# The four-head attention logits of a graph-attention kernel: folded vectors become the weights, x the moving operand

## The edit

The operands of the logits' matmul change places: u is split into hi and lo (16 values for each of 128 features in a tile) and becomes the weights, x_t is split into hi and lo and moves, 256 columns at a time. The product is a tile of 256 columns with the logits in its rows (the first 8 with u's hi, the next 8 with its lo), so it is copied to SBUF by ACT (`f_rows_out`) and transposed back by two PE transposes (`logits_of`); DVE adds the two halves. x_t of chunk c+2 is loaded, rounded (`x_t_round`, ACT) and its remainder taken (`x_t_rest`, DVE) at v = 15 of chunk c. Memory for it comes from `diag`'s place (`x_t_lo`), `t_hi`'s place (`x_t_hi_rest`), and from `h_full`, which now shares `h_lo`'s four slots; for that, the exp waits for `t_done`, where `h_hi` waited before. The steps of the front stand at other values of v: logits' matmuls 1, transposes 3, `logits_out` 4, `diagonal` 4, `spread` 6, and so on (in chunk 0 later still: 4, 6, 7, 7, 9).

```diff
+            def logits_rows(c):
+                pe.wait_ge(x_t_lo_done, (c + 1) * 2)
+                after(pe, g_lo_done, c * GQ - 1)
+                for ft in range(FT):
+                    parts = u_then_batch[:, ft * 4 * NH:ft * 4 * NH + P]
+                    mm(x_ps[0][:, 0:T], parts, x_t_his(c, ft // 2)[:, ft % 2, :, :], start=ft == 0, stop=False)
+                    last = mm(x_ps[0][:, 0:T], parts, x_t_lo[:, :, ft, :], start=False, stop=ft == FT - 1)
+                last.then_inc(logits_mm, 1)
             def logits_of(c):
-                pe.wait_ge(x_t_in, (c + 1) * CP * 16)
-                after(pe, g_lo_done, c * GQ - 1)
-                for p in range(CP):
-                    for ft in range(FT):
-                        last = mm(x_ps[0][:, p * 2 * NH:(p + 1) * 2 * NH],
-                                  attn_flat[:, p * F + ft * P:p * F + (ft + 1) * P], u[:, ft, :],
-                                  start=ft == 0, stop=ft == FT - 1)
+                pe.wait_ge(f_rows_done, c + 1)
+                for p in range(CP):
+                    part = slice(p * P, (p + 1) * P)
+                    last = transpose(x_ps[0][:, T:2 * T][:, part], f_rows[:, part], ident[:, :])
                 last.then_inc(logits_ps, 1)
...
                     if not last:
-                        if v == 1:
+                        if v == (4 if first else 1):
+                            logits_rows(c + 1)
+                        if v == (6 if first else 3):
                             logits_of(c + 1)
-                        if v == 5:
+                        if v == (9 if first else 6):
                             spread(c + 1)
...
+            def x_t_round(c):
+                act.wait_ge(x_t_in, (c + 1) * CP * 16)
+                act.wait_ge(logits_ps, c)
+                act.activation(x_t_hi[:, :, :, :], x_t_raw[:, 0:2, :, :], copy).then_inc(x_t_hi_done, 1)
+                after(act, o_ps, (c - 2) * CP)
+                act.activation(x_t_hi_rest[:, :, :, :], x_t_raw[:, 2:4, :, :], copy).then_inc(x_t_hi_done, 1)
+
+            def f_rows_out(c):
+                act.wait_ge(logits_mm, c + 1)
+                act.activation(f_rows, x_ps[0][:, 0:T], copy).then_inc(f_rows_done, 1)
...
-                    after(act, h_lo_done, c * TILES + v - 1)
-                    act.activation(h_full[:, v % 2, :], h_ps[v % 2][:, 0:T], exp).then_inc(h_exp, 1)
+                    after(act, t_done, c * TILES + v - LAG)
+                    act.activation(h_full[:, v % RING, :], h_ps[v % 2][:, 0:T], exp).then_inc(h_exp, 1)
...
+            act.wait_ge(x_t_in, CP * 16)
+            for k in range(2):
+                act.activation(x_t_first[:, 2 * k:2 * k + 2, :, :], x_t_raw[:, 2 * k:2 * k + 2, :, :], copy)\
+                    .then_inc(x_t_hi_done, 1)
+            f_rows_out(0)
             act.wait_ge(x_first_in, 32)
             for b in range(CB):
                 act.activation(x_split[:, b, :], x_first[:, b, :], copy).then_inc(x_hi_done, 1)
...
+            def x_t_rest(c):
+                for k in range(2):
+                    dve.wait_ge(x_t_hi_done, c * 2 + k + 1)
+                    tt(x_t_lo[:, :, 2 * k:2 * k + 2, :].rearrange("p a f n -> p f a n"),
+                       x_t_raw[:, 2 * k:2 * k + 2, :, :], x_t_his(c, k).bitcast(F32), ALU.subtract)\
+                        .then_inc(x_t_lo_done, 1)
...
-                        if v == 3:
+                        if v == (7 if first else 4):
                             diagonal(c + 1)
```

More of the change, by code:

```diff
@@ L108, in build @@
             pass
+        with nc.sbuf_tensor("x_t_lo", [P, CP, FT, P], F32R) as x_t_lo:
+            pass
         attn = sb("attn", [P, 2, CP, NH, N])
@@ L126, in build @@
         attn2_t_lo = sb("attn2_t_lo", [P, CP, P], F32R)
+        with nc.sbuf_tensor("x_t_hi_rest", [P, FT // 2, CP, P], F32R) as x_t_hi_rest:
+            pass
         t_hi = sb("t_hi", [P, O], F32R)
@@ L269, in load_x_t, with both_x_t, tail @@
                     .then_inc(x_t_in, 16)
-            def front(c):
+            def both_x_t(c):
                 for p in range(CP):
                     load_x_t(c, p)
-                for b in range(CB):
-                    load_x(c, b)
-            def tail(c):
-                for p in range(CP):
-                    sp.wait_ge(o_elu, c * CP + p + 1)
-                    sp.dma_start(mid[bass.ts(c * CP + p, P), :], o_buf[:, :]).then_inc(mid_out, 16)
+            def tail(c, p):
+                sp.wait_ge(o_elu, c * CP + p + 1)
+                sp.dma_start(mid[bass.ts(c * CP + p, P), :], o_buf[:, :]).then_inc(mid_out, 16)
             def iteration(c, par, first, last):
+                if first:
+                    both_x_t(1)
                 if not last:
-                    front(c + 1)
+                    for b in range(CB):
+                        load_x(c + 1, b)
                 if last:
@@ L292, in iteration @@
                 if not first:
-                    tail(c - 1)
+                    tail(c - 1, 0)
+                if has_second(c):
+                    both_x_t(c + 2)
+                if not first:
+                    tail(c - 1, 1)
             def load_o(c, par):
@@ L372, in spread @@
                 for k in range(2):
-                    last = mm(x_ps[0][:, :], same_batch[:, :], diag[:, k, :, :, :].rearrange("p a h n -> p (a h n)"),
+                    last = mm(x_ps[0][:, :], same_batch, diag[:, k, :, :, :].rearrange("p a h n -> p (a h n)"),
                               start=k == 0, stop=k == 1)
@@ L647, in iteration @@
                         wo_round(v)
-                    else:
+                    if not last and v == (5 if first else 2):
+                        f_rows_out(c + 1)
+                    if not first:
                         if v == 2:
@@ L663, in iteration @@
                             x_round(c + 1, v // 3)
-                        if v == 8:
+                        if first and v == 2:
+                            x_t_round(1)
+                        if v == (11 if first else 9):
                             exps(c + 1)
-                        if v in (13, 14):
-                            attn_t_round(c + 1, v - 13)
+                        if v == (14 if first else 13):
+                            attn_t_round(c + 1, 0)
+                        if v == (15 if first else 14):
+                            attn_t_round(c + 1, 1)
+                        if v == 15 and has_second(c):
+                            x_t_round(c + 2)
                     elif v >= TILES - FT:
@@ L670, in iteration @@
                     act.wait_ge(h_elu, c * TILES + v + 1)
-                    after(act, t_done, c * TILES + v - LAG)
-                    act.activation(h_hi[:, v % RING, :], h_full[:, v % 2, :], copy).then_inc(h_hi_done, 1)
+                    act.activation(h_hi[:, v % RING, :], h_full[:, v % RING, :], copy).then_inc(h_hi_done, 1)
             def weights_round(ft):
@@ L1074, in iteration @@
                     pool.wait_ge(h_hi_done, c * TILES + v + 1)
[L1075 to L1076 removed]
+                    tt(h_lo[:, v % RING, :], h_full[:, v % RING, :], h_hi[:, v % RING, :].bitcast(F32), ALU.subtract)\
+                        .then_inc(h_lo_done, 1)
                     if first and v < 2 * FT:
```

74 lines of the change are left out of this document (50 added, 24 removed).

## The program it belongs to

```python
def gat_heads(x, adj, W, a):                     # W: [H,F,O], a: [H,2O]
    Wh = einsum('bnf,hfo->bhno', x, W)
    f1 = einsum('bhno,ho->bhn', Wh, a[:, :O])
    f2 = einsum('bhno,ho->bhn', Wh, a[:, O:])
    e = f1[..., :, None] + f2[..., None, :]
    e = where(e > 0, e, 0.01 * e)
    e = where(adj > 0, e, -1e9)
    return einsum('bhnm,bhmo->bhno', softmax(e, -1), Wh)

h = elu(gat_heads(x, adj, W_heads, a_heads))     # 4 heads, to [b, n, 2048]
out = elu(gat_heads(h, adj, W_out, a_out))       # 1 head
y = maximum(out @ w1 + b1, 0) @ w2 + b2 + out
return layernorm(x + layernorm(y) * gamma + beta)
```

## The kernel as it stood

| | us |
|---|---|
| median of 3 runs (2168.57 to 2170.19) | 2168.59 |
| profiled execution | 2170.8 |
| its span in the trace | 2169.0 |
| PE busy in it | 2125.0 (98%) |
| DVE busy | 1590.4 (73%) |
| POOL busy | 958.3 (44%) |
| ACT busy | 949.7 (44%) |

### One profiled run, no edit

The page is one execution under the profiler, slowest core; times in us unless marked ns, Lnnn a source line. Parts: engine busy times, 40 slices in busy tenths (PEclk is TensorE's granted clock), DMA queues, the critical chain, the costliest instruction groups (busy, mean ns, idle before and its releaser), DMA issues.

```text
span 2169.0 us, 42902 instructions
## 1 busy us (share of the span) xinstructions
PE 2125.0 (98%) x13860; PEld 1923.6 (89%) x13860; DVE 1590.4 (73%) x3202; ACT 949.7 (44%) x2186; POOL 958.3 (44%) x1015
## 2 busy tenths in 40 slices
PE   5999999999999999999999999999999999999997
PEld 2899999999999999999999999999999988999997
DVE  3867776677777767677677777777777669999998
ACT  2544444444444444444444444444444443434443
POOL 3633333333333333333333333333333337777776
PEclk7999999999999999999999999999999999999999
DMA  8011111111111111111111111111111133333342
GB/s 287 30 40 40 39 39 39 39 39 39 39 39 39 39 39 39 39 39 39 39 40 42 40 39 39 39 39 39 39 39 40 44 108 128 134 126 135 121 140 87
DMA packets 73861, 134.04 MB, mean 62 GB/s; under 512 B 8672, under 2 KB 8800, under 8 KB 73824
## 3 DMA queue, kind: packets, MB, share of 16 engines
q1 hardware_dynamic: 73824, 133.57, 18.4%
HBM read 99.98 MB, written 33.55 MB: 62 GB/s over the span
## 4 chain that ended last, share of the span: by engine, by line
PE 93%; POOL 1%; issue 1%; DVE 1%; ACT 0%; DMA 0%; POOLq 0%; DVEq 0%; SPq 0%; ACTq 0%
PE h_ps L415 11%; PE h_ps L417 11%; PE h_ps L416 11%; PE t_ps L431 11%; PE t_ps L430 11%; PE t_ps L429 11%; PE h_ps L509 3%; PE h_ps L511 2%; PE h_ps L510 2%; PE t_ps L525 2%; PE t_ps L523 2%; PE x_ps L364 2%; PE t_ps L524 2%; PE x_ps L399 1%; PE x_ps L400 1%; PE h_ps L400 1%
## 5 line engine op out<-in xcount | busy, mean ns | idle before, releaser
L1075 POOL TENSOR_TENSOR h_lo<-h_full,h_hi 128x256 fp32r<-128x256 f32 x512 | 391.8, 765 | 1045.5 <-ACT h_hi L672 1036.1
L415 PE MATMUL h_ps<-g_hi,wh_hi 128*128 128x256 f32 x2048 | 587.4, 287 | 1.8 <-DVE h_full L893 1.3
L417 PE MATMUL h_ps<-g_hi,wh_lo 128*128 128x256 f32 x2048 | 578.9, 283 | 0.0
L416 PE MATMUL h_ps<-g_lo,wh_hi 128*128 128x256 f32 x2048 | 578.1, 282 | 0.0
L891 DVE TENSOR_SCALAR h_full<-h_full 128x256 f32<-128x256 f32 x512 | 281.6, 550 | 359.0 <-ACT h_full L643 357.8
L431 PE MATMUL t_ps<-wo_hi,h_lo 128*128 128x512 f32 x1024 | 403.6, 394 | 0.0
L430 PE MATMUL t_ps<-wo_lo,h_hi 128*128 128x512 f32 x1024 | 403.2, 394 | 0.0
L429 PE MATMUL t_ps<-wo_hi,h_hi 128*128 128x512 f32 x1024 | 401.9, 393 | 0.0
L415 PEld LDWEIGHTS h_ps<-g_hi,wh_hi 128*128 128x128 f32 x2048 | 386.7, 189 | 16.9 <-DVE h_full L893 2.4
L416 PEld LDWEIGHTS h_ps<-g_lo,wh_hi 128*128 128x128 f32 x2048 | 385.7, 188 | 13.3
L417 PEld LDWEIGHTS h_ps<-g_hi,wh_lo 128*128 128x128 f32 x2048 | 386.1, 189 | 0.0
(11 more groups left out here) (122 smaller groups left out, 3837.2 us busy)
## 6 DMA issues: line engine op xcount, KB each, us to landing
x_dup<-in_x SPq DMA_DIRECT2D x248, 128.0 KB, 2.6
attn<-in_x_t SPq DMA_DIRECT2D x64, 256.0 KB, 2.8
mid<-o_buf SPq DMA_DIRECT2D x64, 256.0 KB, 2.0
o_in<-mid SPq DMA_DIRECT2D x32, 512.0 KB, 3.6
x_again<-in_x SPq DMA_DIRECT2D x32, 512.0 KB, 4.3
out<-res SPq DMA_DIRECT2D x64, 256.0 KB, 2.0
wt_raw<-in_w_heads_t SPq DMA_DIRECT2D x4, 1024.0 KB, 9.5
wh_raw<-in_w_heads SPq DMA_DIRECT2D x4, 1024.0 KB, 17.0
```

The lines of the kernel that those rows point to most:

```text
L415: mm(to, w_hi, g_hi[:, h, ft, :], start=ft == 0, stop=False)
L416: mm(to, w_hi, g_lo[:, h, ft, :], start=False, stop=False)
L417: last = mm(to, w_lo, g_hi[:, h, ft, :], start=False, stop=ft == FT - 1)
L1075: tt(h_lo[:, v % RING, :], h_full[:, v % 2, :], h_hi[:, v % RING, :].bitcast(F32), ALU.subtract).then_inc(h_lo_done, 1)
```

## Measured

The kernel now needs 0.54% less time.

The changed kernel takes 2157.75 us (median of 5 runs, 2156.45 to 2158.72) against 2169.94 us for the kernel before beside it (5 runs): ratio 0.9946, 95% interval 0.9935 to 0.9957. It is faster, by 12.2 us, and 3.3 us above the forecast. The profiled execution took 2156.45 us, with a span of 2154.7 us (before: 2170.8 and 2169.0).

The account below looks back on a forecast made before the run. PE, busy for 98% of the span, was taken to bound the kernel. 2170.8 - 18.3 + 1.5 + 0.7 + 1.5 = 2156.2 us for the profiled execution, 2154.0 for the median, given as 2154.5; range 2149.5 to 2164.5.

Parts of the forecast that it names:

- What is taken from PE, 0.61 us in a chunk: Logits batch and transposes on PE: new work 1.17 us instead of 1.78, 18.3 us over 30 chunks.
- DVE's pair in the hole, cost 0: Two x_t subtractions on DVE, 1.4 to 2.7 us, fall into its 2.27 us hole at a chunk's end: cost 0.
- The tie of spread and diag: PE's spread at 1037.01, POOL's diagonals ready at 1037.03: 0.05 us of waiting in a chunk, 1.5 us in all.
- The sign that I named for it: PE's idle time before L404 (spread) with POOL's diag as releaser, small and in many chunks.
- The bound of 12 us: Upper bound for PE's waiting for diag at spread: 0.4 us in a chunk, 12 us in all.
- the slower rival: POOL's diagonals stretched to 1.48 us each by DVE's softmax work; PE waits 0.85 us a chunk; 2178 us, chance 0.05.
- The steps moved on DVE: Softmax steps move by one v; at v = 6 three meet, elu of v = 7 about 1.3 us late: cost nothing.
- Before the first chunk, +0.7: Start before the first gather: split of u, ACT copy and transposes against a shorter batch; +0.7 us, bounds 0.3 and 1.5.
- Chunk 0, +1.5: Chunk 0: the 2.2 us stand for diag goes, DVE gets more work, x DMAs bind; +1.5 us, bounds -2 and +5.
- chunk 0 and its boundary are worse: Rival: chunk 0 at +5 us or more, DVE behind, PE needing elu and attn_t_lo soon; 2158 to 2160, chance 0.15.

Follow-up runs that it names:

- diag_early: The changed kernel with POOL's diagonals one step sooner (v = 3 instead of 4, in chunk 0 6 instead of 7): 2154.48 us, ratio 0.9934.
- double_early: The changed kernel with diagonals one step sooner and the batch of logits matmuls run twice (8 more in a chunk): 2184.30 us, ratio 1.0067.
- xrest2: The changed kernel with diagonals one step sooner and an unused DVE reduction ahead of each of a chunk's two x_t_rest subtractions: 2155.98 us, ratio 0.9939.
- nolo_early: The changed kernel without the four matmuls with x_t_lo and with diagonals one step sooner: 2148.09 us, ratio 0.9902.
- sched_only: The kernel before, with its old logits matmuls, but its steps at the changed kernel's values of v: 2175.19 us, ratio 1.0028.
- x_dup edit: The changed kernel with ACT's roundings of x_dup in chunk 0 at steps 1, 5, 8, 11 instead of 1, 4, 7, 10: 2155.19 us, ratio 0.9935.
- front_sooner: The changed kernel with early diagonals, x_t's second half before chunk 0's gather, and chunk 0's logits, spread and softmax steps sooner: 2155.74 us, ratio 0.9935.
- nolo: The changed kernel without the four logits matmuls with x_t_lo: 2153.53 us, ratio 0.9933.

## Afterwards

### Why the prediction was right

The forecast was 2154.5 us, its range 2149.5 to 2164.5, and 2157.75 lies in it. By its steps:

- *What is taken from PE, 0.61 us in a chunk.* Right: 0.60 by the period, 0.61 where no tie is in the way (53.45 - 52.84, diag_early), the batch 0.95, the transposes 0.22, and double_early measures the batch at 0.96 by itself. The Trainium skill's "TensorE: Matmul & The Clock Gate", "Back-to-back issue gap", has a figure of about 60 cycles for a short matmul, by which the change would have lost. The same section names the weight loads, and the rows decided: the old batch took 0.106 us an instruction for its 8 columns.
- *DVE's pair in the hole, cost 0.* Right (xrest2), and at 1.3 us below its lower bound of 1.4. The bound took DVE as the one who waits. In these rows DVE began first and POOL was the one made longer, 0.74 to 1.27 us, and this was harmless, since POOL has idle time there. The Trainium skill's "SBUF — State Buffer", section "SBUF: two separate sides", says of a VectorE instruction with two SBUF inputs and a GpSimd one that reads SBUF that whichever starts first holds the shared ports and the other waits. The trace agrees from the other side: here it was POOL that started second and got longer.
- *The tie of spread and diag.* The spread was forecast 14.10 us behind the batch and came 14.12 behind. The diagonals end some 0.2 us ahead of it. I had added 0.05 us in each chunk, 1.5 us in all; it is 0.5 us in all: period 52.857 with the tie, 52.841 without it (diag_early). The sign that I named for it, idle time before L404 in many chunks, is there on PEld and in nine chunks. The bound of 12 us did not come, nor did the stretched diagonals of the slower rival, in the saturated chunks: 1.10 and 1.04 us. In chunk 0 one took 1.49.
- *The steps moved on DVE.* Harmless in the saturated chunks, as said; no idle time of PE is left there. But I did not see the second tie, DVE's elu of v = 1 against head(3). It costs nothing until someone saves more PE work ahead of it (nolo_early).
- *Before the first chunk, +0.7.* Wrong in sign in the pair of profiles: -1.4 us. But 1.0 us of it is there already when `u_rows` starts, ahead of what is changed, and the first gather of runs with the same code up to there falls anywhere from 47.03 to 48.35; that of sched_only, with the old code, was at 47.49 and that of the kernel before at 48.45. So most of it is scatter of the start. One part is real: the batch ran at full clock (eight within 0.95 us), where I had priced it and the transposes at half.
- *Chunk 0, +1.5.* The term that was mis-sized: +4.8 us. The bounds of -2 and +5 held it, barely. The rival "chunk 0 and its boundary are worse" had the size, and its reason (DVE is behind, `attn_t_lo` is late) a part of the cause: the stand for `attn_t_lo` is 0.91 us, and there was none before. The larger part is the stand for the diagonal, 4.15 instead of 2.21 us, and the clock behind it. The step that failed is "`diag` at v = 7 instead of 3 takes away the 2.2 us for which PE stood for it": I moved the diagonals past two more of ACT's roundings and did not carry the chain ACT waits for `x_dup`, `h_hi`, `h_lo`, weight remainder, diagonal through chunk 0, as I did for a saturated chunk. I had its parts: the longest wait for `x_dup`, 3.9 us, and POOL's stretched diagonals.

In sum, 2170.8 - 17.9 + 4.8 - 1.4 + 0.2 = 2156.5 against 2156.45 measured in the profiled execution, where the prediction's sum was 2156.2. That this sum came so near is luck: chunk 0 was 3.3 us worse than forecast, the start 2.1 and the tie 1.0 us better. Against the median (2157.75) the miss is 3.3 us, which is chunk 0's size only by chance, as the median is 1.3 us above the profiled execution.

What stays open: why POOL's chain scatters from chunk to chunk by the 0.1 to 0.3 us that decide whether the spread's weight load is late, and the other half of the 0.8 us of sched_only's later chunks. Nor does any run tell how much of chunk 0's 4.8 us would go with the x_dup edit and `attn_t_lo` alone, without the other steps sooner.

### What to carry to other kernels

Where one engine is saturated, price a change by the starts of its instructions in a row, the slower first ones behind included; that gave the 0.61 us of a chunk. A row without a bracket doesn't mean that nobody waited: look at the weight loads and at the distances of the starts. Then do the same chain of waits for the irregular first chunk as for the regular ones: the step that the change moves goes behind whatever in-order wait is already there, and its stand may become the bottleneck's. When a stand is long, look at what its engine's queue was doing one wait earlier: moving the victim (diag_early, front_sooner) gained 2.4 us or shifted the stand, and asking one step later for the load that everybody stood behind gained 3.1, or 5.7 once the steps were sooner. And when work is left out and the gain does not show, try the leaving out once more with the first suspect moved: in nolo the diagonal looked like the culprit for all of it, and the elu had the larger part.
